# Expert blocks: one transpose of all gates behind the second item's products, and VectorE's first multiplies inside the routing

### Which function is being tuned?

```python
def _L2_ffn_ref(x, gate_w, gate_b, w1, b1, w2, b2):      # E = 8, TOP_K = 2, D = 128, H = 512
    raw_weights = softmax(flat_x @ gate_w + gate_b)
    top_w, top_idx = top_k(raw_weights, 2)
    gate_output = (one_hot(top_idx) * top_w[..., None]).sum(-2)
    h = gelu(einsum('td,edh->teh', flat_x, w1) + b1, approximate=False)
    return einsum('ted,te->td', einsum('teh,ehd->ted', h, w2) + b2, gate_output)

def _L3_ffn_ref(hidden_states, router_w, w1, w2, w3):     # E = 8, TOP_K = 2, D = 128, F = 256
    probs = softmax(x @ router_w)
    routing_weights, selected_experts = top_k(probs, 2)
    routing_weights = routing_weights / routing_weights.sum(-1)
    gate = silu(einsum('td,edf->tef', x, w1))
    up = einsum('td,edf->tef', x, w3)
    h = gate * up * combine[:, :, None]                   # combine: routing_weights by expert
    return einsum('tef,efd->td', h, w2)
```

### What was edited?

The 16 transposes of 8 columns each become one transpose of lg as a 128x128 tile, whose partitions are then (s, b, expert). TensorE does it after the up products of the second item instead of after those of the first, and its result is in bank 7 of PSUM, no longer in banks 4 to 7, so that the first down product need not wait for ScalarE's copy. ScalarE copies it once, and the two stores to DRAM take 64 partitions each. In layer 1, VectorE's two multiplies of the first item stand between the comparisons of the routing and the sum over them; and the gating of the first item stands after the low parts (hL) of the second item, not ahead of them.

```diff
-            gT = own(f"gT_{layer}", [E, S, BLK])
+            gT = own(f"gT_{layer}", [P, P])
...
+                sp.wait_ge(gs["gT"], layer + 1)
                 for s in range(S):
-                    sp.wait_ge(gs["gT"], S * layer + s + 1)
-                    sp.dma_start(gd[layer].rearrange("e (b s n) -> e b s n", b=B, s=S)[:, :, s, :],
-                                 gT[:, s, :].rearrange("e (b n) -> e b n", b=B)).then_inc(gs["st"], 16)
+                    sp.dma_start(gd[layer].rearrange("e (b s n) -> s b e n", b=B, s=S)[s], gT[s * B * E:(s + 1) * B * E, :]).then_inc(gs["st"], 16)
...
                     if isinstance(j, int) and item == 0:
-                        for s in range(S):
-                            act.wait_ge(gs["gp"], S * layer + s + 1)
-                            act.activation(gT[:, s, :].rearrange("p (a b) -> p a b", a=2), ps[0:E, 4 + 2 * s:6 + 2 * s, :], ACT.Copy).then_inc(gs["gT"], 1)
+                        act.wait_ge(gs["gp"], layer + 1)
+                        act.activation(gT[:], ps[:, 7, 0:P], ACT.Copy).then_inc(gs["gT"], 1)
...
                     pe.wait_ge(gs["g"], layer + 1)
-                    for s in range(S):
-                        for b in range(B):
-                            x = pe.transpose(ps[0:E, 4 + 2 * s + b // 4, (b % 4) * P:(b % 4 + 1) * P], lg[:, s * B + b, :], ident)
-                        x.then_inc(gs["gp"], 1)
+                    pe.transpose(ps[:, 7, 0:P], lg[:].rearrange("p r e -> p (r e)"), ident).then_inc(gs["gp"], 1)
...
                 def down(j, k, last):
                     item, p = 2 * NCH * j + k, place(k, last)[0]
-                    if isinstance(j, int) and item == 0:
-                        pe.wait_ge(gs["gT"], S * (layer + 1))
...
                 up(0, 0, False)
-                gates_transposed()
                 for j, k, last in rounds(pe):
                     if not (last and k == 2 * NCH - 1):
                         up(j, k + 1, last)
+                    if isinstance(j, int) and j == 0 and k == 0:
+                        gates_transposed()
                     down(j, k, last)
...
                 chv.done(k)
+                def multiplied_up(j, k):
+                    item = 2 * NCH * j + k
+                    for h in range(hc):
+                        dve.wait_ge(z["act"], item * hc + h + 1)
+                        dve.tensor_tensor(hraw[:, k % 2, h, :], hraw[:, k % 2, h, :], ps[:, 2 * h + 1, :], ALU.mult).then_inc(z["hm"], 1)
+                if layer == 1:
+                    multiplied_up(0, 0)
                 chv.wait()
                 chv.done(dve.tensor_reduce(lg[:], cmp[:], AX.X, ALU.add))
...
-                    if layer == 1:
-                        for h in range(hc):
-                            dve.wait_ge(z["act"], item * hc + h + 1)
-                            dve.tensor_tensor(hraw[:, k % 2, h, :], hraw[:, k % 2, h, :], ps[:, 2 * h + 1, :], ALU.mult).then_inc(z["hm"], 1)
-                    if layer == 1:
+                    if layer == 1 and not (isinstance(j, int) and item == 0):
+                        multiplied_up(j, k)
+                    late = layer == 0 or (isinstance(j, int) and item == 1)
+                    if not late:
                         before(gated, j, k, last)
                     for g in range(2):
                         ...
-                    if layer == 0:
+                    if late:
                         before(gated, j, k, last)
```

### What did one profiled run look like?

How to read it: one execution, slowest core, us unless ns; L and a number is a source line. 1 busy time by engine, 2 the same in 40 slices (tenths; PEclk the granted TensorE clock), 3 DMA queues, 4 the chain that set the end, 5 groups by cost and what they waited for, 6 DMA issues and landing times. The chain is left out here.

```text
span 683.9 us, 10050 instructions
## 1 busy us (share of the span) xinstructions
PE 614.9 (90%) x3226; PEld 485.7 (71%) x3226; DVE 541.7 (79%) x1142; ACT 401.2 (59%) x787; POOL 148.4 (22%) x114
## 2 busy tenths in 40 slices
PE   7998987997999999999997988888857889999996
PEld 3784665885678888887876877777645568888874
DVE  1738479975788778878788799999968679999987
ACT  3612221103778888888874788888863445555553
POOL 0095055754411101111012111111103011111100
PEclk9898587998899999999999555555557899999999
DMA  4000000001032210221000000000001032222211
GB/s 176 1 0 1 0 1 0 1 1 63 19 140 92 94 61 32 92 92 62 0 1 1 0 2 0 1 0 0 1 1 47 24 127 85 94 89 94 86 54 46
DMA packets 9699, 28.78 MB, mean 42 GB/s; under 512 B 960, under 2 KB 3264, under 8 KB 9536
## 3 DMA queue, kind: packets, MB, share of 16 engines
q1 hardware_dynamic: 9664, 28.34, 12.1%
HBM read 27.15 MB, written 1.18 MB: 41 GB/s over the span
## 5 line engine op out<-in xcount | busy, mean ns | idle before, releaser
L1249 DVE TENSOR_TENSOR hL<-hraw,hH 128x1024 fp32r<-128x1024 f32 (+1 forms) x128 | 131.5, 1053 | 35.7 <-ACT hH L1009 35.2
L1083 PE MATMUL ps<-xH,wH 128*128 128x512 f32 x256 | 103.0, 402 | 1.8 <-DVE xL L1154 1.2
L1013 ACT ACTIVATE hraw<-ps,bias 128x512 f32<-128x512 f32 x128 | 86.8, 686 | 29.7 <-PE ps L1085 25.3
L1085 PE MATMUL ps<-xH,wL 128*128 128x512 f32 x256 | 101.9, 398 | 0.0
L1084 PE MATMUL ps<-xL,wH 128*128 128x512 f32 x256 | 101.8, 398 | 0.0
L944 POOL TENSOR_TENSOR wL<-wraw,wH 128x1024 fp32r<-128x1024 f32 (+1 forms) x16 | 36.4, 2277 | 238.6 <-DVE wH L1135 238.6
L1097 PE MATMUL ps<-hH,wH 128*128 128x512 f32 x192 | 76.1, 397 | 7.0 <-DVE hL L1249 7.0
L1099 PE MATMUL ps<-hH,wL 128*128 128x512 f32 x192 | 75.9, 395 | 0.0
L1098 PE MATMUL ps<-hL,wH 128*128 128x512 f32 x192 | 75.5, 393 | 0.0
L1018 ACT ACTIVATE hraw<-ps 128x512 f32<-128x512 f32 x64 | 38.4, 600 | 51.4 <-PE ps L1085 49.8
L1009 ACT ACTIVATE hH<-hraw 128x1024 fp32r<-128x1024 f32 x64 | 67.5, 1055 | 1.0
(11 more groups left out here) (238 smaller groups left out, 1214.1 us busy)
## 6 DMA issues: line engine op xcount, KB each, us to landing
G<-gates_scratch SPq DMA_DIRECT2D x32, 512.0 KB, 4.7
wraw<-in_ex SPq DMA_DIRECT2D x8, 514.5 KB, 5.5
wraw<-in_ex SPq DMA_DIRECT2D x8, 384.0 KB, 5.1
w<-in_pack SPq DMA_DIRECT2D x1, 1420.5 KB, 7.7
xs<-in_x SPq DMA_DIRECT2D x4, 256.0 KB, 4.4
out<-acc SPq DMA_DIRECT2D x4, 256.0 KB, 2.1
w<-in_pack SPq DMA_DIRECT2D x1, 501.0 KB, 3.7
gates_scratch<-gT SPq DMA_DIRECT2D x4, 32.0 KB
```

Source lines behind the costliest of these rows:

```text
L1013: act.activation(hraw[:, k % 2, h, :], ps[:, h, :], ACT.Gelu, bias=bias[:, place(k, last)[0], h:h + 1]).then_inc(z["act"], 1)
L1083: pe.matmul(o, wH[:, p, at:at + P], xa, start=True, stop=False)
L1085: x = pe.matmul(o, wL[:, p, at:at + P], xa, start=False, stop=True)
L1249: dve.tensor_tensor(hL[:, k % 2, g * half:(g + 1) * half, :], src, hi.bitcast(F32), ALU.subtract).then_inc(z["hl"], 1)
```

### How long did it take before?

| | us |
|---|---|
| median of 3 runs | 688.29 (687.18 to 689.33) |
| the profiled execution's own time | 685.83 |
| its span | 683.9 |
| PE busy | 614.9 (90%) |
| DVE busy | 541.7 (79%) |
| ACT busy | 401.2 (59%) |
| mean granted TensorE clock | 0.845 |

### Did it help?

Run time stayed within half a per cent, down by 0.41%.

| | before | changed |
|---|---|---|
| median of the measurement (20 runs each) | 687.19 us | 684.53 us |
| ratio, changed to before | | 0.9959, 95% interval 0.9946 to 0.9972 |
| the profiled execution's own time | 685.83 us | 686.89 us |
| its span | 683.9 us | 685.1 us |
| PE / DVE / ACT busy | 614.9 / 541.7 / 401.2 us | 614.0 / 541.5 / 397.6 us |

The change takes 0.41% off, 2.8 us (1.9 to 3.7); the two medians are 2.7 us apart. One of the 20 runs of the kernel before took 2983 us; the median hardly moves with it. What can be compared is a stretch inside a block, counted from the block's first up product, as long as the block starts alike in both traces (see the first experiment).

What follows compares the result with a forecast made beforehand. The starts of the two expert blocks were taken to count, with TensorE almost gapless behind them. Gains of 1.6 us (first block) and 3.1 us (second) make 4.7 us off 688.3: 683.6 us, range 681.3 to 686.6.

Steps and rivals of the forecast that it cites:

- The first down product 1.9 us earlier: First block: second item's up products start at once, one transpose follows, hL becomes the limit; first down product 1.9 us earlier.
- What is won at a start should reach the end: Both expert blocks: TensorE's item loop behind the starts runs almost without a gap, so gains of 1.6 and 3.1 us should last.
- taking 0.3 us back: First block: VectorE waits for the gates, so 0.3 us is taken off the 1.9 us, leaving a gain of 1.6 us.
- The gates come half a microsecond sooner: First block: gates come only about half a microsecond sooner, since ScalarE copies them behind the second up products.
- In SBUF about 1.8 us sooner: Second block: transposes and copies shrink, so gates reach SBUF about 1.8 us sooner; gating can start near 547.0, not 548.79.
- The delay by the multiplies: Second block: two multiplies (1.28 us) inside the routing, with a short wait for ScalarE, delay the gates by about 1.7 us.
- The gap moves and is not gone: Second block: the wait moves from the second down product to the fourth up product, starting at 549.9 against 553.05; gain 3.1 us.
- as it was: Second block: TensorE's lower clock after the gap, 0.63 us per matmul instead of 0.39, was left unchanged in the forecast.
- The way to the other side: Both blocks: gates' transfers land late (8.0 us against 3.8 to 4.7), each giving back about 4 us: 691 us; slower 0.04.

Runs made afterwards that it cites:

- the first experiment: The change in the first expert block alone, second block as before, against the kernel before: 686.09 us, ratio 0.9986 (0.9966 to 1.0005).

### Why was the prediction half right?

The kernel became faster, by 2.8 us (1.9 to 3.7) by the ratio; the medians are 687.2 and 684.5 us. The forecast was 4.7 us and 683.6 us. That the time lies nearer to its forecast than the gain does is luck: the forecast started from 688.3 us, the median of three runs.

Main cause of what was measured: in the second expert block the second item's up products no longer wait for the end of the routing, and hL of the second item no longer waits behind the gates' load, so the fourth up product starts 19.8 us into the block in place of 21.7. With the transpose behind the second up products, the other two parts are both needed: with the gating alone put back the kernel took 687.35 us (ratio to before 1.0000), with the two multiplies alone put back 689.93 us (1.0027). But the whole is not: the kernel before with the one transpose alone, in the old place and with no other part of the change, took 684.97 us, which the noise does not part from 684.53, and it too reached the fourth up product after 19.8 us, by another way: its gates came sooner, so the gating began 15.1 us into the block in place of 17.4. Main cause of the missing 1.9 us: at the start of both blocks the arrival of the gates, and not TensorE, decides, and it came later than forecast. With the wait for the gates' load taken out of both blocks, and other numbers in place of the gates, the kernel took 679.6 us.

- **"The first down product 1.9 us earlier", since hL becomes the limit.** The limit was named rightly: TensorE waited 1.16 us for hL. The size was wrong, since hL came later too. The first down product came 9.0 us into the first block in three traces of the new code and 8.1 in one, against 9.2 and 8.9 with the old.
- **"What is won at a start should reach the end", because the item loop has no gap.** This step failed for the first block. The loop had a gap already: the third down product waited 0.79 us for hL, which stands behind the gating, which waits for the gates, and which took 4.55 us beside GpSimd's wL in place of 2.35. The forecast gave 1.6 us of gain there, after taking 0.3 us back. Traces whose first block starts alike, with the router at the lower clock, have 21.3 and 21.1 us from the first up product to the third down product with the old code and 21.6 and 20.8 with the new. Where the router ran at the full clock the new code took 21.0 us twice, and 21.1 us where the one transpose stood ahead of the second up products and TensorE waited 2.7 us for it; no trace of the old code has this start, and a gain of some 2 us there is possible (an estimate). With the change in this block alone the time fell by 1.0 us (-0.3 to 2.3), so the forecast is not excluded by the time.
- **"The gates come half a microsecond sooner" in the first block.** Missed in the trace of the changed kernel: the 16 transposes and two copies got shorter, but the transpose queued behind the second up products. It ran 7.55 us into the block (184.23 - 176.68), where the old ones began at 4.67 us (180.54 - 175.87); the gating began at 14.85 us, against 14.50 before (190.37 - 175.87). In the three other traces of the new code the gating began at 14.0 to 14.3 us, near the forecast, but two of these have the other start.
- **"In SBUF about 1.8 us sooner" in the second block.** This is the term that cost most. The copy ended 1.2 us sooner, but the gating started 17.27 us into the block, against 17.39 before: 0.1 us sooner. The delay by the multiplies was put at 1.7 us and was 2.6: ScalarE's second result came late, as the first up products ran longer at the lower clock, and VectorE waited 1.51 us for it. In the trace with the gating put back, where that slow stretch was short, the delay was 1.5 us. And from the end of the last gate copy to the gating took 7.4 us instead of 6.3: the loads were issued 1.0 us sooner, but took 4.8 us from the first issue to the use in place of 3.9. Why is open.
- **The gap moves and is not gone.** This held: 3.43 us ahead of the fourth up product, where 2.40 us had stood ahead of the second down product. The fourth up product was forecast 3.1 us sooner and came 1.84 us sooner. The forecast left the lower clock "as it was"; but the slow stretch began at about the same time into the block, so with an earlier start more of the fourth up products fell into it, and 1.1 us was left at the third down product (1.1 to 1.9 us over two traces of the old code and two of the new).
- **The way to the other side** was a late landing of the gates, at 691 us (683.6 and twice 4 us make 691.6). It did not happen as such: over all loads the median was 4.8 us against 4.7. But the wait for them is what both blocks hang on: with that wait taken out of both, 4.0 us less than changed was measured, 5.1 us less in block 2 by the trace and 0.8 us in block 1 beside traces with the same start. The traces' sum is above the measured 4.0 us.

The clock seems to have taken a part. Over 52 runs, those timed beside the later experiments, the kernel before had a mean granted clock of 0.8423 (standard error 0.0005), over 20 runs the changed one 0.8390 (0.0008). Within one kernel, runs with 0.001 less clock took 0.3 us more, which would make 1 us; part of the fall is only that the removed time was not at the low clock. This is a correlation and was not tested apart.

What stays open: the two blocks alone gave -1.0 and -0.7 us, each with an interval that holds zero, and their sum is below the 2.8 us of both. Traces that start alike show 0.0 us in the first block, and the means of two against two show 1.5 us in the second. The split of the measured gain between the blocks is therefore not settled. A copy of the gates ahead of the two hH on ScalarE was not tried, nor was hL kept apart from wL.

At the start of the second block 6 up matmuls ran at the lower clock in the kernel before and 13 in the changed one; with the gating alone put back, the same code up to there, it was 6 again. The Trainium skill, TensorE: Matmul & The Clock Gate, section "Part 1: The HAM clock gate", says of the start of a kernel that the number of slow matmuls differs between runs of the same kernel; the traces agree in kind, in the middle of a kernel. It bears on how little one trace says here.

### What carries over to other kernels?

When an engine's start is made earlier, look two or three items on for the next wait that the same late input ends; if it is there already, as 0.8 us of idle was here, the gain can stop at it. Time the smallest part of a change alone: here one transpose in place of sixteen took 684.97 us, and the whole change 684.53. Before two traces are compared, see that the stretch starts alike: the first block began 2 us later behind its input in four of eight traces. Moving a short step "behind" a long one on an in-order engine delays everything that hangs on the step: 5 us in the worst case here, for a transpose of 0.3 us. For a chain through DRAM (7.4 us from copy to use), first put its consumer as late as the order allows, which was worth 2.8 us here (687.35 against 684.53 us); taking the wait away altogether, with other numbers in place of the gates, was worth another 4.0, so that is a bound and not a gain to be had.

### What did the runs show of the hardware?

- Two VectorE subtractions with both inputs in SBUF (hL, 1.23 us each when alone) took 4.55 us together beside a GpSimd subtraction (wL), which took 3.30 us in place of 2.40 to 2.79. The second of the two hL ended 1.1 us after wL, as if it had run behind it. The Trainium skill, SBUF — State Buffer, section "Who interferes with whom", says that a VectorE instruction with two SBUF inputs contends with a GpSimd instruction that reads SBUF; the trace agrees, since 1.23 + 2.40 + 1.2 = 4.8 us in a row is about the 4.55 us seen.
- The 0.5 MB loads of the gates behind 64 KB of stores: 1.3 us from the end of the stores' issue to the first load's (1.7 us with the old stores), and 3.9 to 4.8 us from there to the use.
- At the gap of 2.4 to 4.2 us on TensorE in the second block the granted clock fell to its lower level (1.2 GHz) for 3.4 us in four traces and for 6.8 us in three; without the gap, in the kernel that didn't wait for the gates, it stayed at 2.4 GHz.
